# A windowed attention stage: stationary values in four quarters of the array, row sums from a product with ones, and earlier last router pieces

### What does this kernel compute?

```python
H, KV, D = (8, 2, 64)
...
scores = jnp.tanh(scores / SOFTCAP) * SOFTCAP
probs = jax.nn.softmax(scores.astype(jnp.float32), axis=-1).astype(v.dtype)
out = jnp.einsum('bhqk,bhkd->bhqd', probs, v)
out = out.transpose(0, 2, 1, 3).reshape(b, s, H * D)
return jnp.einsum('bso,ho->bsh', out, Wo)
```

### Which lines change?

The product of the values used the exponentials as the stationary operand (64 by 128) and the values, with a column of ones beside them, as the moving one; the result had query rows on partitions, was divided by the column of sums, and was turned by four transposes on TensorE ahead of the output product. Now the values are stationary (64 by 64), the exponentials move (256 columns), and the result comes out with the head dimension on partitions, so `o_turn` goes. The sums come from the same product with a 64 by 64 block of ones and stand on every partition of a head, so the reciprocal covers 128 by 2 by 256 elements instead of 128 by 2 by 4. ScalarE and VectorE split the result into float16 halves from SBUF instead of PSUM. All pieces behind the turn stand one place earlier, and for the last four tiles the router's turn, take, logits and keep stand four places earlier still.

```diff
-    AFTER = 38
+    AFTER, SOONER = 33, 4
...
+    R_TURN, R_TAKE, R_LOGITS, R_KEEP = ({BEGIN[t] + off - (SOONER if t >= TILES - 4 else 0): t for t in range(TILES)} for off in (33, 34, 35, 36))
...
         def divide(t):
             dve.wait_ge(pv_done, t + 1)
-            got = bank_bc[:, :, 0:4 * (HD + 1)].rearrange("p s (c d) -> p s c d", d=HD + 1)
-            V.reciprocal(rs[:, :, :], got[:, :, :, HD]).then_inc(inverted, 1)
+            wait(dve, ohi, t)
+            wait(dve, olo, t)
+            V.reciprocal(of[:, :, :], bank_bc[:, :, 4 * HD:8 * HD]).then_inc(inverted, 1)
             dve.wait_ge(inverted, t + 1)
-            wait(dve, ot_done, t)
-            V.tensor_tensor(of[:, :, :, :], got[:, :, :, 0:HD], rs[:, :, :].rearrange("p s (c o) -> p s c o", o=1).to_broadcast([128, 2, 4, HD]),
-                            ALU.mult).then_inc(of_ready, 1)
+            V.tensor_tensor(of[:, :, :], bank_bc[:, :, 0:4 * HD], of[:, :, :], ALU.mult).then_inc(of_ready, 1)
...
         def o_low(t):
             dve.wait_ge(ohi, t + 1)
-            V.tensor_tensor(turned_rows(oT[1][:, :, :]), bank_d[:, :].rearrange("p (s h q) -> p s h q", s=2, h=4), turned_rows(oT[0][:, :, :]),
+            V.tensor_tensor(turned_rows(oT[1][:, :, :]), of[:, :, :].rearrange("p s (h q) -> p s h q", h=4), turned_rows(oT[0][:, :, :]),
                             ALU.subtract).then_inc(olo, 1)
...
         def o_high(t):
-            act.wait_ge(ot_done, t + 1)
+            act.wait_ge(of_ready, t + 1)
             wait(act, wo_done, t)
-            nc.scalar.copy(oT[0][:, :, :].rearrange("p h (s q) -> p s h q", s=2), bank_d[:, :].rearrange("p (s h q) -> p s h q", s=2, h=4)).then_inc(ohi, 1)
+            nc.scalar.copy(oT[0][:, :, :].rearrange("p h (s q) -> p s h q", s=2), of[:, :, :].rearrange("p s (h q) -> p s h q", h=4)).then_inc(ohi, 1)
...
         def values(t):
...
-            for q in range(2):
-                for hp in range(2):
-                    for kv in range(2):
-                        at = (hp * 2 + kv) * (HD + 1)
-                        last = nc.tensor.matmul(bank_bc[:, q, at:at + HD + 1], ms[64 * q:64 * q + 64, kv, 2 * hp:2 * hp + 2, :].rearrange("p h q -> p (h q)"),
-                                                vx[t % 2][64 * q:64 * q + 64, kv, :], start=True, stop=True)
+            for left, lo in ((vx[t % 2][:, :, :], 0), (None, 4 * HD)):
+                for kv in range(2):
+                    for q in range(2):
+                        at = slice(64 * q, 64 * q + 64)
+                        last = nc.tensor.matmul(bank_bc[64 * kv:64 * kv + 64, q, lo:lo + 4 * HD], ones[at, :] if left is None else left[at, kv, :],
+                                                ms[at, kv, :, :].rearrange("p h q -> p (h q)"), start=True, stop=True)
             last.then_inc(pv_done, 1)
             issued["values"] += 1
-
-        def o_turn(t):
-            pe.wait_ge(of_ready, t + 1)
-            wait(pe, a_ready, t)
-            for q in range(2):
-                for hp in range(2):
-                    at = (q * 2 + hp) * 128
-                    last = nc.tensor.transpose(bank_d[:, at:at + 128], of[:, q, 2 * hp:2 * hp + 2, :].rearrange("p v d -> p (v d)"), ident[:, :])
-            last.then_inc(ot_done, 1)
-            issued["o"] += 1
 
         def output(t):
...
-            pe.wait_ge(olo, issued["o"])
+            pe.wait_ge(olo, t + 1)
+            wait(pe, a_ready, t)
```

More of the change, by code:

```diff
@@ L881, in fp4_and_attention @@
     (A_STATS, A_NORM, A_TURN, A_TAKE, A_QKV, A_ROTATE, A_ROPE, A_MEANS, A_CENTRE, A_SQUARE, A_VARS, A_SCALE, A_QK_TURN, A_QK_TAKE, A_SCORES, A_MASK,
-     A_EXP, A_VALUES, A_DIVIDE, A_O_TURN, A_O_HIGH, A_O_LOW, A_OUT, A_FINISH, A_STORE, R_ROOT, R_NORM, R_HIGH, R_LOW, R_STORE, R_TURN, R_TAKE, R_LOGITS, R_KEEP) = (
-        by_tile(off) for off in (0, 1, 2, 3, 4, 5, 6, 7, 8, 9, 10, 12, 13, 14, 15, 16, 17, 18, 19, 20, 21, 22, 23, 24, 25, 25, 26, 27, 28, 29, 34, 35, 36, 37))
+     A_EXP, A_VALUES, A_DIVIDE, A_O_HIGH, A_O_LOW, A_OUT, A_FINISH, A_STORE, R_ROOT, R_NORM, R_HIGH, R_LOW, R_STORE) = (
+        by_tile(off) for off in (0, 1, 2, 3, 4, 5, 6, 7, 8, 9, 10, 12, 13, 14, 15, 16, 17, 18, 19, 20, 21, 22, 23, 24, 24, 25, 26, 27, 28))
+    R_TURN, R_TAKE, R_LOGITS, R_KEEP = ({BEGIN[t] + off - (SOONER if t >= TILES - 4 else 0): t for t in range(TILES)} for off in (33, 34, 35, 36))
     CHUNKS = 64
@@ L913, in fp4_and_attention @@
     ro, xc, sq = (sb(f"s_{n}", [128, NH, HD]) for n in ("ro", "xc", "sq"))
-    nrm, vx = sb("s_nrm", [128, QK, HD]), two("s_vx", [128, 2, HD + 1])
+    nrm, vx = sb("s_nrm", [128, QK, HD]), two("s_v", [128, 2, HD])
     sm, nm, vs, va, rr, rf = (sb(f"s_{n}", [128, NH]) for n in ("sm", "nm", "vs", "va", "rr", "rf"))
@@ L917, in fp4_and_attention @@
     ms = sb("s_ms", [128, 2, 4, HD])
-    rs, of = sb("s_rs", [128, 2, 4]), sb("s_of", [128, 2, 4, HD])
+    of, ones = sb("s_of", [128, 2, 4 * HD]), sb("s_ones", [128, HD])
     oT = [sb(f"s_oT{s}", [128, 4, 128], F16) for s in range(2)]
@@ L941, in fp4_and_attention @@
     (a_fst, a_stats, a_pst, a_r1, a_xn, a_turned, a_xhi, a_xlo, qkv_done, v_out, rot, roped, fst2, summed, centred, squared, var_ready, pst3, rf_ready, normed,
-     turned, taken, sc_done, masked, tanhed, pr_ready, pv_done, inverted, of_ready, ot_done, ohi, olo, wo_done, a_ready) = (
+     turned, taken, sc_done, masked, tanhed, pr_ready, pv_done, inverted, of_ready, ohi, olo, wo_done, a_ready) = (
         sem(f"s_{n}") for n in ("fst", "stats", "pst", "r1", "xn", "turned0", "xhi", "xlo", "qkv_done", "v_out", "rot", "roped", "fst2", "summed", "centred",
                                 "squared", "var_ready", "pst3", "rf_ready", "normed", "turned", "taken", "sc_done", "masked", "tanhed", "pr_ready", "pv_done",
-                                "inverted", "of_ready", "ot_done", "ohi", "olo", "wo_done", "a_ready"))
+                                "inverted", "of_ready", "ohi", "olo", "wo_done", "a_ready"))
     (r_fst, r_stats, r_pst, r_r1, r_xn, r_high, r_low, r_turned, r_taken, lg_done, lg_ready) = (
@@ L1103, in scale @@
             V.tensor_tensor(nrm[:, :, :], xc[:, 0:QK, :], spread(rf[:, 0:QK], HD), ALU.mult)
-            V.tensor_tensor(vx[t % 2][:, :, 0:HD], xc[:, QK:NH, :], spread(rf[:, QK:NH], HD), ALU.mult).then_inc(normed, 1)
+            V.tensor_tensor(vx[t % 2][:, :, :], xc[:, QK:NH, :], spread(rf[:, QK:NH], HD), ALU.mult).then_inc(normed, 1)
         def causal(t):
@@ L1154, in _ @@
             V.memset(raw[p][96:128, 0:D], 0.0).then_inc(blanked, 1)
-        for p in range(2):
-            V.memset(vx[p][:, :, HD:HD + 1], 1.0)
+        V.memset(ones[:, :], 1.0)
         dve.wait_ge(wgh, 1)
@@ L1405, in _ @@
     def _(pe):
-        issued = {"x": 0, "scores": 0, "qkv": 0, "qk": 0, "values": 0, "rows": 0, "logits": 0, "o": 0}
+        issued = {"x": 0, "scores": 0, "qkv": 0, "qk": 0, "values": 0, "rows": 0, "logits": 0}
         def x_turn(t):
@@ L1579, in _ @@
                 values(A_VALUES[s])
-            if s in A_O_TURN:
-                o_turn(A_O_TURN[s])
             if s in A_OUT:
```

### What does the profiler show before the change?

One profiled execution on the slowest core, in us unless ns is written; L12 is line 12 of the kernel. 1 busy time (PEld: TensorE's weight loads), 2 busy tenths in 40 slices (PEclk: granted clock), 3 DMA queues, 4 the chain that ended last, 5 costly groups with the idle time before them and its releaser, 6 DMA issues. The chain is left out here.

```text
span 1516.7 us, 25631 instructions
## 1 busy us (share of the span) xinstructions
PE 1294.7 (85%) x8732; PEld 840.1 (55%) x8748; DVE 817.1 (54%) x1821; ACT 670.2 (44%) x1273; POOL 515.5 (34%) x577
## 2 busy tenths in 40 slices
PE   4989989999738877499999999999987726999994
PEld 4978879889514443244455555555544314666662
DVE  2576566775649886324457556655655372222221
ACT  2666645665436666133254444345422202434441
POOL 2131301312036664123335344434525202444432
PEclk9899897997969999699999999999997757999998
DMA  8236243241222221133223334433309123565542
GB/s 182 65 99 146 86 117 92 73 132 48 71 74 76 83 76 49 49 111 108 63 90 119 105 114 139 130 113 102 127 34 390 49 93 115 133 131 104 134 86 38
DMA packets 98426, 157.21 MB, mean 104 GB/s; under 512 B 26784, under 2 KB 56992, under 8 KB 97696
## 3 DMA queue, kind: packets, MB, share of 16 engines
q1 hardware_dynamic: 89776, 122.43, 26.7%
q0 software_dynamic: 8128, 18.88, 6.7%
q10 hardware_dynamic: 432, 14.68, 2.3%
HBM read 111.91 MB, written 44.04 MB: 103 GB/s over the span
## 5 line engine op out<-in xcount | busy, mean ns | idle before, releaser
L355 PE MATMUL t_pp<-t_px,t_tr 128*128 128x128 f32 (+7 forms) x1408 | 210.2, 299 | 5.8 <-ACT t_tr L232 2.0
L355 PEld LDWEIGHTS t_pp<-t_px,t_tr 128*128 128x128 f32 x1408 | 192.5, 213 | 27.1 <-issue 20.0
L230 ACT COPY t_tr<-t_tt 64x512 f32<-64x512 f32 x176 | 101.8, 578 | 118.2 <-PE t_tt L322 114.3
L1895 PE MATMUL e_up<-f_arena,e_xTt 128*128 (+1 forms) x576 | 137.1, 317 | 4.4 <-ACT e_xTt L1953 4.4
L1430 PE MATMUL f_gate<-w_arena,f_arena 128*128 128x512 f16 x528 | 122.7, 382 | 1.4 <-DVE w_arena L1048 1.4
L1430 PE MATMUL f_up<-w_arena,f_arena 128*128 128x512 f16 x528 | 121.2, 379 | 1.8 <-DVE f_o L1062 1.8
L322 PE MATMUL t_tt<-t_ident,t_px 128*64 128x128 f32 x704 | 115.0, 290 | 0.0
L1988 DVE SCALAR_TENSOR_TENSOR e_hid<-e_up,e_sl 128x352 f32<-128x352 f32 x36 | 18.9, 524 | 178.0 <-PE e_up L1895 158.7
L1868 POOL DMA_INDIRECT out_dram<-e_y,e_token x36 | 56.4, 1566 | 128.0 <-ACT e_y L1963 71.1
L1213 POOL TENSOR_TENSOR w_arena<-f_hid,w_arena 128x512 f16<-128x512 f32 x44 | 52.4, 1191 | 133.6 <-ACT w_arena L1305 133.6
L732 PE MATMUL a_up<-a_w,a_xT 128*128 128x512 bf16 (+1 forms) x369 | 83.6, 379 | 10.5 <-DVE a_sv L567 7.7
(11 more groups left out here) (322 smaller groups left out, 2754.4 us busy)
## 6 DMA issues: line engine op xcount, KB each, us to landing
a_raw<-in_ternary_in SPq DMA_DIRECT2D x48, 352.0 KB, 3.1
w_raw<-in_w SPq DMA_DIRECT2D x32, 352.0 KB, 3.1
w_part<-w_part SPq DMA_DIRECT2D x64, 176.0 KB, 1.9
f_words<-in_fp_words SPq DMA_DIRECT2D x24, 352.0 KB, 3.0
w_arena<-h SPq DMA_DIRECT2D x32, 256.0 KB, 2.9
w_part<-w_part SPq DMA_DIRECT2D x48, 128.0 KB, 1.8
f_arena<-w_part ACTq DMA_DIRECT2D x1, 5632.0 KB, 16.5
w_arena<-w_part ACTq DMA_DIRECT2D x1, 5632.0 KB, 31.0
```

Source lines behind the costliest of these rows:

```text
L230: nc.scalar.copy(tr[0:64, hs, :], tt[s][0:64, :, :])
L355: last = nc.tensor.matmul(o, left, right, start=True, stop=True)
L1895: last = nc.tensor.matmul(up[p][own, half, 0:F], xT[p][:, xpart * KD + k, own], w1[wp][:, bass.ds(w + at, F)], start=(n == 0), stop=(n == ...
```

### How long did it take before?

| | us |
|---|---|
| median of 3 runs | 1516.83 |
| profiled execution, its own time | 1518.61 |
| its span | 1516.7 |
| TensorE matmul busy over the span | 1294.7 (85%) |
| VectorE busy over the span | 817.1 (54%) |
| ScalarE busy over the span | 670.2 (44%) |
| 815 to 1130 us: TensorE / VectorE / ScalarE busy, of 315 | 306.50 / 190.76 / 135.78, granted TensorE clock 1.00 |
| 1130 to 1221 us: TensorE / VectorE / ScalarE busy, of 91 | 63.19 / 42.24 / 24.25, granted TensorE clock 0.71 |

### What was expected?

TensorE was taken as the limit from 815 to 1130 us, then a chain of latencies. Savings of 9 - 2 + 1 = 8 us gave 1509 us, 8 in 10 between 1497 and 1521.

### Did it help?

Run time stayed within half a per cent, down by 0.35%.

The kernel after the change takes 1513.18 us (median of 20 runs, 1506.66 to 1522.94) against 1519.47 us (20 runs) before: a ratio of 0.9965, interval 0.9949 to 0.9982, that is 5.3 us (2.7 to 7.7) saved; the two medians themselves lie 6.3 us apart.

The account below looks back on a forecast made before the run.

Parts of the forecast that it names:

- TensorE saves about 9 us in the saturated part: From 815 to 1130 us: cheaper value products and no turn save about 0.9 us a tile over some eleven tiles.
- the wide reciprocal takes about 3.5 us, from 6.6 ns for each further element: On VectorE, each tile: the reciprocal grows from 8 to 512 elements a partition, about 3.5 us against 0.2.
- VectorE stays below saturation, so local waits give back about 2 us: In the TensorE-bound stretch: VectorE's share rises but stays below saturation; 2 us of the gain allowed for local waits.
- the forecast's 72%: VectorE's share of the stretch from 815 to 1130 us, rising from 61% to about 72% with eleven wide reciprocals.
- the last router pieces four places sooner save about 3 us: After 1130 us: last two row turns, 2.95 us apart, no longer queue behind each other; counted in about 3 us saved.
- the tail is about 1 us shorter in all: After 1130 us, a chain of latencies: savings set against five tiles' added reciprocals leave 1 us, the least certain term.
- the five reciprocals of the tail lie on the chain with all of their 16 us, and stalls in the saturated part eat the rest: Rival for tail and saturated stretch: about 1524 us; no chance of its own, slower by over 0.2% given 0.20.

### Why the time was forecast well and its terms were not

The main cause of the outcome: a reciprocal of 512 elements on VectorE in place of 8, 3.36 us against 0.20 for each of sixteen tiles, gave back 18.2 of the 23.1 us that the rest of the change won in the stage. With everything of the change but a narrow reciprocal the stage took 475.4 us, with the wide one 493.6, before the change 498.6. Of the 23.1 us, 10.8 lie in the saturated part (up to the projections of the thirteenth tile), 9.2 in the chain of the last tiles, 3.0 in the last router pieces and 0.2 behind them.

- *Forecast: TensorE saves about 9 us in the saturated part.* Right. With the narrow reciprocal that part is 10.8 us shorter than before (386.4 to 375.6), and TensorE's busy time in it is 10.4 us shorter (382.0 to 371.6). Sixteen instructions of 64 by 64 with 256 columns took 1.02 us from start to start, under the 1.25 forecast, while the trace gives a single one a median of 376 ns (sums) or 427 ns (values): they ran side by side. The Trainium skill, "TensorEngine Tiling (Array Packing)", section Overview, says that the array can work as four independent tiles of 64 by 64; the trace agrees.
- *Forecast: the wide reciprocal takes about 3.5 us, from 6.6 ns for each further element.* Right: 3355 ns, which is 6.3 ns for each element past the first. By the trace it takes 4.8 times as long as the multiplication of the same 512 elements (692 ns). The Trainium skill, "VectorE: DVE Perf Modes", section "Walkthrough: the 8-slice pipeline in each mode", says that it runs as an iterated divide with a repeat count of 8; no run here shows the repeats themselves.
- *Forecast: VectorE stays below saturation, so local waits give back about 2 us.* This step failed: the term, for which no row was given, measured 11.6 us. VectorE was indeed busy only 67% of that part (261.0 of 387.2 us; the forecast's 72% set eleven reciprocals against a stretch of 315 us in which only nine lie), but a mean share says nothing of where the 3.36 us stand. In the second and third block of the MLP they stand in VectorE's queue, which is in order, shortly ahead of the block's last hidden tile, which the first down product needs. TensorE waited 4.17 and 3.92 us there instead of 1.14 and 1.07, and then ran at 1.2 GHz for a while, so that the next eleven products took 4.85 and 4.11 us instead of 2.53. At these two places together 10.5 of the 11.6 us were lost (the third tile to the fourth took 37.3 us with the wide reciprocal and 31.4 with the narrow one, the seventh to the eighth 36.7 against 32.0). With the last hidden tile taken ahead of four further pieces behind the reciprocal, and nothing else changed, 7.1 us of it came back. The trace of the kernel before had shown the same queue, with TensorE waiting 1.14 us for it.
- *Forecast: the last router pieces four places sooner save about 3 us.* Right: 3.0 us from the last row half to the last logits, 4.0 us in the whole stage, measured by putting those pieces back alone.
- *Forecast: the tail is about 1 us shorter in all.* Mis-sized: it is 5.8 us shorter, of which the router pieces are 3.0 and the chain of the last tiles 2.6. In that chain the change without its wide reciprocal saved 9.2 us (102.2 to 93.0), and TensorE's busy time fell by 10.0 us (73.4 to 63.3); how the 9.2 divide between the new products, the missing turn and the earlier pieces was not measured. Five wide reciprocals, 15.8 us of extra work, cost 6.7 there; what hid the rest of them was not traced. The forecast took TensorE to be at half clock in the tail; its granted clock there averaged 0.71, between the two levels.
- *Forecast of the other side: the five reciprocals of the tail lie on the chain with all of their 16 us, and stalls in the saturated part eat the rest.* The weights were the other way round: 6.7 us were lost in the tail and 11.6 in the saturated part, for which this rival named no size. Added to the kernel before, the wide reciprocal cost 7.2 us in the tail's chain and 14.6 in the saturated part.

So a total of 8 us was forecast and 5.3 (2.7 to 7.7) measured, but that they lie so near is luck, by two errors that partly cancel: the saturated part was forecast 7 us shorter and came out 0.8 us longer, the tail was forecast 1 us shorter and came out 5.8 us shorter.

### What carries over to other kernels?

When work moves from the engine that bounds a stage to one that is off the path, read not only its share but its queue at the stage's turning points: which piece there releases the bounding engine, and how long the new instruction holds it up. A layout that spreads a quantity over partitions makes the same few numbers cost as much as a full tile; here that one instruction, once a tile, gave back 18.2 of 23.1 us. Where it can't be made narrow, move the piece that the bounding engine waits for further up in the queue; here taking it ahead of four pieces brought 7.1 us.

### What did the runs show of the hardware?

A reciprocal on VectorE takes 3355 ns for 512 float32 elements a partition from PSUM, 205 for 8 (strided), and 153 for one. An idle time of TensorE of 4.17 us cost more than itself: after it the granted clock read 0.50 over the next 5 us, and eleven products took 4.85 us instead of 2.53. And a change of the tiling seems to cost little but something: twelve matmuls of 128 by 128 ahead of the 64 by 64 ones took 2.69 us from their start to the next start (789.02 to 791.71), and as many ahead of another 128 by 128 product 2.60 (792.73 to 795.33). That the tiling is the cause is inferred from such pairs; no run isolates it.
